# A three-layer CIN kernel: all seven K-tiles of layer 0 in rounded halves

**Profiler page.** The page is one execution under the profiler, slowest core; times in us unless marked ns, Lnnn a source line. Parts: engine busy times, 40 slices in busy tenths (PEclk is TensorE's granted clock), DMA queues, the critical chain, the costliest instruction groups (busy, mean ns, idle before and its releaser), DMA issues. The chain is left out here.

```text
span 1972.8 us, 35165 instructions
## 1 busy us (share of the span) xinstructions
PE 1953.4 (99%) x8656; PEld 1581.0 (80%) x8656; DVE 1729.1 (88%) x5948; ACT 1595.8 (81%) x5402; POOL 1786.8 (91%) x1118
## 2 busy tenths in 40 slices
PE   9999999999999999999999999999999999999997
PEld 5778888888888888888888888888888888888886
DVE  6988898888998888988889988889888899888898
ACT  5778888888888888888888878888888888787786
POOL 5999999999999999999999999999999999999887
PEclk9999999999999999999999999999999999999999
DMA  8221022210112110122101222102222012120000
GB/s 217 43 41 40 6 43 42 41 42 18 27 43 42 41 35 10 43 43 41 42 13 33 43 42 41 29 17 43 42 41 41 9 38 43 41 42 5 4 5 2
DMA packets 57694, 72.73 MB, mean 37 GB/s; under 512 B 18134, under 2 KB 27975, under 8 KB 57491
## 3 DMA queue, kind: packets, MB, share of 16 engines
q1 hardware_dynamic: 56031, 70.04, 16.9%
q10 hardware_dynamic: 1460, 0.46, 0.1%
HBM read 68.91 MB, written 1.57 MB: 36 GB/s over the span
## 5 line engine op out<-in xcount | busy, mean ns | idle before, releaser
L540 ACT ACTIVATE products<-inner,xrow 128x128 f32<-128x128 f32 x4985 | 1420.4, 372 | 329.6 <-PE inner L936 325.3
L753 DVE SCALAR_TENSOR_TENSOR w0t<-inner,xrow,w0t 128x128 f32<-128x128 f32 x4608 | 1300.5, 344 | 162.0 <-PE inner L936 152.4
L934 PE MATMUL inner<-wh,ph 128*128 128x512 f32 (+1 forms) x2560 | 1042.8, 407 | 1.4 <-ACT ph L525 1.3
L936 PE MATMUL inner<-wh,pl 128*128 128x512 f32 (+1 forms) x2560 | 987.4, 386 | 0.0
L935 PE MATMUL inner<-wl,ph 128*128 128x512 f32 (+1 forms) x2560 | 986.4, 385 | 0.0
L409 POOL TENSOR_TENSOR wide<-wide,products 128x1024 f32<-128x1024 f32 x383 | 887.6, 2318 | 108.2 <-ACT products L540 89.7
L934 PEld LDWEIGHTS inner<-wh,ph 128*128 128x128 f32 x2560 | 481.0, 188 | 119.3 <-DVE w0t L753 16.1
L935 PEld LDWEIGHTS inner<-wl,ph 128*128 128x128 f32 x2560 | 481.8, 188 | 110.8 <-issue 24.1
L936 PEld LDWEIGHTS inner<-wh,pl 128*128 128x128 f32 x2560 | 480.4, 188 | 93.4
L409 POOL TENSOR_TENSOR wide<-products 128x1024 f32<-128x1024 f32 x128 | 308.1, 2407 | 19.4 <-ACT products L540 19.2
L421 POOL TENSOR_TENSOR wide<-wide 128x512 f32<-128x512 f32 x128 | 166.3, 1300 | 9.9
(11 more groups left out here) (58 smaller groups left out, 839.8 us busy)
## 6 DMA issues: line engine op xcount, KB each, us to landing
x<-x SPq DMA_DIRECT2D x62, 546.0 KB
x<-x SPq DMA_DIRECT2D x31, 468.0 KB
xa<-x SPq DMA_DIRECT2D x96, 78.0 KB
xrow<-xr SPq DMA_DIRECT2D x64, 78.0 KB, 3.4
ws<-w SPq DMA_DIRECT2D x8, 512.0 KB, 11.2
out<-outb SPq DMA_DIRECT2D x96, 16.0 KB, 1.4
ws<-w SPq DMA_DIRECT2D x2, 448.0 KB, 13.4
x<-x SPq DMA_DIRECT2D x2, 234.0 KB
```

The lines of the kernel that those rows point to most:

```text
L540: ins = nc.scalar.activation(products[:, n % PRODUCT_SLOTS, cols], inner[POOL][n % ODD_SLOTS][:, cols], ACT.Copy, scale=xrow[layer - 1][:, ...
L753: ins = nc.vector.scalar_tensor_tensor(to, source, scalar, sum_, ALU.mult, ALU.add)
L934: nc.tensor.matmul(to, ph[k][:, rows], high, start=True, stop=False)
L936: nc.tensor.matmul(to, pl[k][:, rows], high, start=False, stop=True).then_inc(inner_ready[e], 1)
```

**Timings so far.**

| what | value |
|---|---|
| median of 3 runs (lowest to highest) | 1973.68 us (1972.74 to 1977.83) |
| profiled execution, its own time | 1974.9 us |
| profiled execution, its span | 1972.8 us |
| TensorE matmuls busy | 1953.4 us, 99% |
| GpSimd busy | 1786.8 us, 91% |
| VectorE busy | 1729.1 us, 88% |
| ScalarE busy | 1595.8 us, 81% |
| granted TensorE clock | 0.997 of full |

**Reference program.**

```python
prev = x
logit = []
for k in range(3):
    h = prev.shape[1]                       # 39, then 128, 128
    z = einsum('bmd,bhd->bdmh', x, prev).reshape(b, D, m * h)
    t = einsum('bdc,co->bdo', z, ws[k]) + bs[k]      # 128 units
    t = transpose(t, (0, 2, 1))
    t = t / sqrt(sum(t * t, axis=(-2, -1), keepdims=True))
    logit.append(t)
    prev = t
return sum(concatenate(logit, axis=1), axis=-1)
```

**Modification.** All seven K-tiles of layer 0 are made in rounded halves, from tile 4 on (before: four of seven, from tile 3 on). VectorE makes all seven products of such a tile, three of them near the end of the tile before (`NEXT_Z0_AT`) and four early in the next (`Z0_AT`); ScalarE rounds them, and GpSimd makes only the rests. The copy of the left operand into `acc0` (`left0`) moves from group 1 to group 34 of the tile before. The halves have one buffer each in place of two, and a semaphore, `halves_used`, tells when TensorE has read a K-tile of them. `LAYER0_AT` is closer together. Tiles 1 to 3 keep float32 matmuls and a split of the products between VectorE and GpSimd, with the products of tile 3 made by GpSimd in tile 1. One more dummy matmul stands at the start.

```diff
-LAYER0_AT = [10, 11, 12, 14, 15, 17, 19]
+LAYER0_AT = [10, 11, 12, 13, 15, 16, 17]
-Z0_DVE_AT = {8: 0, 14: 1, 20: 2, 26: 3}
+NEXT_Z0_AT = {134: 0, 141: 1, 148: 2}
+Z0_AT = {8: 3, 14: 4, 20: 5, 26: 6}
+SECOND_Z0_DVE_AT = {8: 0, 14: 1, 20: 2, 26: 3}
+NEXT_LEFT_AT = 34
-SPLIT0 = 4
-SPLIT0_FROM = 3
-Z0_POOL_AT = {(0, 3): 4, (2, 0): 5, (3, 0): 6}
+SPLIT0_FROM = 4
+FIRST_POOL = 4
-SECOND_Z0_POOL_AT = {(1, 3): (0,), (1, 4): (1, 4), (2, 0): (2, 5), (3, 0): (3, 6)}
-LOW_Z0_AT = {(1, 0): (0, 1), (1, 2): (2,), (1, 3): (3,)}
-HIGH_Z0_AT = {4: 0, 11: 1, 12: 2, 13: 3}
+THIRD_Z0_POOL_AT = {(1, 0): (0, 1), (1, 2): (2,), (1, 3): (3,), (1, 4): (4,), (2, 0): (5,), (3, 0): (6,)}
+LOW_Z0_AT = {(1, 0): (0, 1), (1, 2): (2,), (1, 3): (3,), (2, 0): (4,)}
+LATE_LOW_Z0_AT = {(0, 2): 5, (0, 3): 6}
+HIGH_Z0_AT = {12: 0, 13: 1, 15: 2, 17: 3, 19: 4, 35: 5, 38: 6}
...
-        zh = [sb(f"zh{b}", [128, SPLIT0, ROWS], f32r) for b in range(2)]
-        zl = [sb(f"zl{b}", [128, SPLIT0, ROWS], f32r) for b in range(2)]
+        zh = sb("zh", [128, K0, ROWS], f32r)
+        zl = sb("zl", [128, K0, ROWS], f32r)
...
+        def wait_used(eng, i, j):
+            if i > SPLIT0_FROM and j < K0 - 1:
+                eng.wait_ge(halves_used, (i - 1 - SPLIT0_FROM) * (K0 - 1) + j + 1)
+            if i > SPLIT0_FROM and j == K0 - 1:
+                eng.wait_ge(acc0_ready, i)
...
-                    if n == LEFT_AT and SPLIT0_FROM <= i + 2 < TILES:
-                        left0(i + 2)
+                    if n == LEFT_AT and i == 1:
+                        left0(2)
+                    if n == NEXT_LEFT_AT and SPLIT0_FROM <= i + 3 < TILES:
+                        left0(i + 3)
...
-                    if n in Z0_DVE_AT and SPLIT0_FROM <= i + 2 < TILES:
-                        z0_product(i + 2, Z0_DVE_AT[n])
+                    if n in SECOND_Z0_DVE_AT and i == 1:
+                        z0_product(2, SECOND_Z0_DVE_AT[n])
+                    if n in Z0_AT and SPLIT0_FROM <= i + 2 < TILES:
+                        z0_product(i + 2, Z0_AT[n])
+                    if n in NEXT_Z0_AT and SPLIT0_FROM <= i + 3 < TILES:
+                        z0_product(i + 3, NEXT_Z0_AT[n])
...
-                if i >= SPLIT0_FROM and j < SPLIT0:
+                if i >= SPLIT0_FROM:
                     pe.wait_ge(zl_ready, z0_low(i, j))
-                    pe.wait_ge(w0l_ready, 1)
-                    nc.tensor.matmul(acc0[:], w0h[0:p, j, :], zh[i % 2][0:p, j, :], start=first, stop=False)
-                    nc.tensor.matmul(acc0[:], w0l[0:p, j, :], zh[i % 2][0:p, j, :], start=False, stop=False)
-                    mm = nc.tensor.matmul(acc0[:], w0h[0:p, j, :], zl[i % 2][0:p, j, :], start=False, stop=last)
+                    pe.wait_ge(w0l_ready, 2)
+                    nc.tensor.matmul(acc0[:], w0h[0:p, j, :], zh[0:p, j, :], start=first, stop=False)
+                    nc.tensor.matmul(acc0[:], w0l[0:p, j, :], zh[0:p, j, :], start=False, stop=False)
+                    mm = nc.tensor.matmul(acc0[:], w0h[0:p, j, :], zl[0:p, j, :], start=False, stop=last)
+                    if not last:
+                        mm.then_inc(halves_used, 1)
...
-            keep_busy(1)
+            keep_busy(2)
```

More of the change, by code:

```diff
@@ L88 @@
 FIRST_LEFT_AT = 4
-SPLIT0 = 4
-SPLIT0_FROM = 3
-LAYER0_ORDER = [*range(SPLIT0, K0), *range(SPLIT0)]
-Z0_POOL_AT = {(0, 3): 4, (2, 0): 5, (3, 0): 6}
+SPLIT0_FROM = 4
+FIRST_POOL = 4
 FIRST_Z0_POOL_AT = {(0, 2): 4, (0, 3): 5, (0, 4): 6}
-SECOND_Z0_POOL_AT = {(1, 3): (0,), (1, 4): (1, 4), (2, 0): (2, 5), (3, 0): (3, 6)}
-LOW_Z0_AT = {(1, 0): (0, 1), (1, 2): (2,), (1, 3): (3,)}
-HIGH_Z0_AT = {4: 0, 11: 1, 12: 2, 13: 3}
+THIRD_Z0_POOL_AT = {(1, 0): (0, 1), (1, 2): (2,), (1, 3): (3,), (1, 4): (4,), (2, 0): (5,), (3, 0): (6,)}
+LOW_Z0_AT = {(1, 0): (0, 1), (1, 2): (2,), (1, 3): (3,), (2, 0): (4,)}
+LATE_LOW_Z0_AT = {(0, 2): 5, (0, 3): 6}
+HIGH_Z0_AT = {12: 0, 13: 1, 15: 2, 17: 3, 19: 4, 35: 5, 38: 6}
 HIGH_W0_AT, LOW_W0_AT = 22, 86
-assert sorted([*Z0_DVE_AT.values()]) == list(range(SPLIT0))
+assert [*NEXT_Z0_AT.values(), *Z0_AT.values()] == list(range(K0))
 FIRST_SPLIT = 4
@@ L104 @@
 FIRST_LOW1_AT = {69: 0, 99: 1}
-assert sorted([*Z0_DVE_AT.values(), *Z0_POOL_AT.values()]) == list(range(K0))
-assert [*Z0_POOL_AT.values()] == [*FIRST_Z0_POOL_AT.values()] == list(range(SPLIT0, K0))
-N_Z0 = (len(Z0_DVE_AT), len(Z0_POOL_AT))
+assert [*SECOND_Z0_DVE_AT.values(), *FIRST_Z0_POOL_AT.values()] == list(range(K0))
+N_Z0 = (len(SECOND_Z0_DVE_AT), len(FIRST_Z0_POOL_AT))
 def cin(nc, x2, xr, eye, w0a, w0b, w1, w2, b0, b1, b2, out):
@@ L157, in cin @@
         outb = sb("outb", [128, 3, TB])
-        zh = [sb(f"zh{b}", [128, SPLIT0, ROWS], f32r) for b in range(2)]
-        zl = [sb(f"zl{b}", [128, SPLIT0, ROWS], f32r) for b in range(2)]
-        w0h = sb("w0h", [128, SPLIT0, UNITS], f32r)
-        w0l = sb("w0l", [128, SPLIT0, UNITS], f32r)
+        zh = sb("zh", [128, K0, ROWS], f32r)
+        zl = sb("zl", [128, K0, ROWS], f32r)
+        w0h = sb("w0h", [128, K0, UNITS], f32r)
+        w0l = sb("w0l", [128, K0, UNITS], f32r)
         inner = [[bank(f"inner{e}_{n}") for n in range((EVEN_SLOTS, ODD_SLOTS)[e])] for e in (DVE, POOL)]
@@ L200, in cin @@
         zl_ready = sem("zl_ready")
+        halves_used = sem("halves_used")
         w0h_ready = sem("w0h_ready")
@@ L375, in z0_low, with left_no @@
         def z0_low(i, j):
-            return (i - SPLIT0_FROM) * SPLIT0 + j + 1
+            return (i - SPLIT0_FROM) * K0 + j + 1
+        def wait_used(eng, i, j):
[3 more added lines that the diff above has]
+                eng.wait_ge(acc0_ready, i)
+        def left_no(i):
+            return i if i < SPLIT0_FROM - 1 else i - 1
         def z0_count(e, i):
-            made = [K0, N_Z0[DVE], 0] if e == DVE else [0, N_Z0[POOL], K0]
-            return sum(made[:i]) + max(i - len(made), 0) * N_Z0[e]
+            made = [K0, N_Z0[DVE], N_Z0[DVE], 0] if e == DVE else [0, N_Z0[POOL], N_Z0[POOL], K0]
+            return sum(made[:i]) + (max(i - len(made), 0) * K0 if e == DVE else 0)
         def low_weights(eng, ops, e, k, n):
@@ L438, in z0_low_half @@
                 pool.wait_ge(zh_ready, z0_low(i, j))
-                pool.wait_ge(acc0_ready, i - 1)
-                nc.gpsimd.tensor_tensor(zl[i % 2][0:p, j, :], z[0:p, j, :], zh[i % 2][0:p, j, :].bitcast(f32),
+                wait_used(pool, i, j)
+                nc.gpsimd.tensor_tensor(zl[0:p, j, :], z[0:p, j, :], zh[0:p, j, :].bitcast(f32),
                                         ALU.subtract).then_inc(zl_ready, 1)
             def operand0(i, v, q):
-                if i == 0:
+                if i < SPLIT0_FROM - 2:
                     if (v, q) in FIRST_Z0_POOL_AT:
-                        z0_product(1, FIRST_Z0_POOL_AT[v, q])
-                    for j in SECOND_Z0_POOL_AT.get((v, q), ()):
-                        z0_product(2, j)
+                        z0_product(i + 1, FIRST_Z0_POOL_AT[v, q])
+                    if i == 1:
+                        for j in THIRD_Z0_POOL_AT.get((v, q), ()):
+                            z0_product(3, j)
                 elif i + 2 < TILES:
@@ L452, in operand0 @@
                         z0_low_half(i + 2, j)
-                    if (v, q) in Z0_POOL_AT:
-                        z0_product(i + 2, Z0_POOL_AT[v, q])
+                if SPLIT0_FROM <= i + 1 < TILES and (v, q) in LATE_LOW_Z0_AT:
+                    z0_low_half(i + 1, LATE_LOW_Z0_AT[v, q])
             def tile(i, last=False):
@@ L504, in left0 @@
                 wait_left(act, i)
-                act.wait_ge(pl_ready[0], max(i - 1, 1))
+                act.wait_ge(pl_ready[0], left_no(i))
                 act.wait_ge(z0_ready[DVE], z0_count(DVE, i))
@@ L514, in z0_high_half @@
                 act.wait_ge(z0_ready[DVE], z0_count(DVE, i) + j + 1)
-                act.wait_ge(acc0_ready, i - 1)
-                nc.scalar.activation(zh[i % 2][0:p, j, :], x0[i % 2][0:p, j, :], ACT.Copy).then_inc(zh_ready, 1)
+                wait_used(act, i, j)
+                nc.scalar.activation(zh[0:p, j, :], x0[i % 2][0:p, j, :], ACT.Copy).then_inc(zh_ready, 1)
             def w0_high_half():
-                p = PER_K * FIELDS
                 act.wait_ge(w0_summed, 2)
-                nc.scalar.activation(w0h[0:p, :, :], w0s[0:p, 0:SPLIT0, :], ACT.Copy).then_inc(w0h_ready, 1)
+                for p, a, b in ((PER_K * FIELDS, 0, K0 - 1), (LAST_K0, K0 - 1, K0)):
+                    nc.scalar.activation(w0h[0:p, a:b, :], w0s[0:p, a:b, :], ACT.Copy).then_inc(w0h_ready, 1)
             def high0(i):
@@ L763, in z0_product @@
             def z0_product(i, j):
-                dve.wait_ge(xa_ready, max(i - 1, 1))
+                dve.wait_ge(xa_ready, left_no(i))
                 wait_x0(dve, i)
@@ L769, in w0_low_half @@
             def w0_low_half():
[L771 to L774, removed]
+                dve.wait_ge(w0h_ready, 2)
+                for p, a, b in ((PER_K * FIELDS, 0, K0 - 1), (LAST_K0, K0 - 1, K0)):
```

(22 more changed lines are left out.)

**After the run.** Run time went up by 1.5%.

The changed kernel takes 2004.12 us (median of 4 runs, 2003.55 to 2006.84), the kernel before 1973.21 us beside it: 1.0153 times as long, 95% interval 1.014 to 1.0166. That is 30.9 us slower.

A forecast was written before the change was run, and what follows sets the result against it. The prediction took TensorE to bound the kernel: 13.6 us saved in layer 0, less some 6 us of stall from VectorE's lag, leaves about 8 us, so 1966 us, range 1959 to 1981.

The forecast's parts named there:

- TensorE bounds the kernel: From 120 to 1800 us TensorE shows next to no gap, so a saving there counts in full unless another engine delays it.
- layer 0 in halves: On TensorE, a K-tile takes 0.92 us in place of 1.09; 80 more K-tiles in halves save 13.6 us.
- Three products: Moved from GpSimd to VectorE late in the tile, 1.8 us in all; 0.86 us idle around the turn absorbs part.
- the lag carried on: About 0.9 us of VectorE lag enters the first quarter; 0.2 to 0.3 us a tile stalls TensorE, some 6 us.
- The strongest way to the other side: First quarter: bank lead already used up, all 0.9 us of lag stalls, about 1985 us; chance of over 0.3% slower 0.20.
- ScalarE's copies: Three more copies, where layer 0 delays TensorE anyway or near the tile's end, should cost little; no size given.
- GpSimd's swap: On GpSimd, three products a tile are replaced by three subtractions of the same length.

**Why the prediction was wrong.**

The main cause of the slowdown: the three products moved to VectorE late in the tile make it lag, and TensorE, which has no time to spare, stalls for want of a free bank, 1.16 us a tile. With those three products made one column wide and all else of the change left in, the kernel took 1974.7 us, 1.0001 times the kernel before; with them whole it takes 2004.1 us.

A tile is 40 groups of matmuls, 0 to 39, and its turn is groups 38 and 39 and the next tile's 0 and 1. TensorE's lead is the number of groups it can go ahead before it needs a bank that VectorE has yet to read.

- **TensorE bounds the kernel, and layer 0 in halves saves 0.17 us a K-tile, 0.5 us a tile, 13.6 us in all.** The mechanism held, the size was off. The 0.17 us came from one K-tile in halves of tile 2 with 0.92 us; in tiles 5 to 28 that stretch took 0.94 us before, so that a K-tile saves 0.15 us. The four that were in halves already take about 0.03 us longer each after the change. The stretch of layer 0 is 0.30 us shorter, so 8.4 us over 28 tiles.
- **Three products add 0.60 us each to VectorE, and idle time around the turn takes up about half.** Held for the 0.60 us; the idle time is used up, and VectorE works without a gap from the products into the stall. With the square of layer 0 moved out of the way (the fifth point) 1.00 us of the 1.8 us came back as a stall at the turn, so about half was taken up.
- **Of the lag carried on, only 0.2 to 0.3 us a tile comes back as a stall.** This is the step that failed. It rested on no row; the stall was 1.16 us a tile, some 32 us over 28 tiles, and alone more than the whole gain. With the square moved it was still 1.00 us, no less than the 0.9 us of lag that the prediction had worked out. The argument counted on a lead of nearly three groups. At the turn groups 37, 39 and 1 share a bank, and TensorE leads by two; it stops there, ahead of group 39, before the first quarter of the next tile is reached.
- **The strongest way to the other side: all the lag becomes a stall in the first quarter, 1985 us.** The right mechanism, at the second place where the lead runs out. With the three banks going round in turn across the tiles, so that the lead is three there too, the stall left groups 38 and 39 and came back as 0.87 us in groups 2 to 9; the kernel took 2000.4 us. With that and the square of the next point moved too, it took 1985.2 us, still slower than before.
- **ScalarE's copies cost little.** The sum had no term for them, and one of them has a part in 0.27 us a tile, 7.6 us in all. The copies do not cause the turn's stall, but the one at group 19 stands ahead of the square of layer 0; VectorE waits 0.84 us for that square and TensorE 0.27 us at group 21. With the square moved to group 18, ahead of that copy, the 0.27 us were gone, the turn's stall fell by 0.16 us, and the kernel took 1992.2 us. How much of the delay is the copy's own 0.52 us, and how much the shorter group 19, was not tried.
- **GpSimd's swap costs nothing.** Held: a rest takes 1302 ns where a product took 1300 ns, and TensorE's waits for GpSimd's sums come to 1.1 us over the whole run.

The sum with measured terms: 28 x (1.16 + 0.27 - 0.30) = 31.6 us slower, against 30.9 measured.

The Trainium skill, Perfetto Trace Analysis, "Identifying the Most-Contended Engine", says that matmul busy time is a poor measure of how near TensorE is to its limit. The trace agrees: matmul busy time rose from 1953.4 to 1969.3 us, though layer 0 became 0.30 us a tile shorter, so part of the stall counts as busy. The same page, "Optimization Strategy", says that the most-contended engine can change over time. Here VectorE is busy for 88% of the whole span, but for all of the 7.4 us from 696.00 to 703.41 us in a tile.

**What to carry to other kernels.**

Work moved to an engine with idle time is free only if that idle time lies in the same stretch: VectorE had about 7 us a tile to spare (53.3 of 60.4 us busy), but 5 us of that lay in the stretch of layer 0 (14.1 of 19.1 us busy), where the products could not stand because their operand's bank was in use. Take the slack from windows of a few microseconds, and the number of buffers from the table of slots at each step, its wrap-around above all: a rotation of three over 40 groups had a lead of two at the turn of the tile, ahead of groups 39 and 1. When a stall goes away by giving one more buffer, look for it at the next place where the lead runs out before counting the gain.

**What the runs showed of the hardware.**

A matmul of 512 columns in halves started 0.227 us after the one before it in group 8, ahead of layer 0 (1.36 us for six). In the changed kernel it took 0.234 us in groups 16 and 17, which hold a K-tile of layer 0 in halves (2.11 us for nine), and still 0.233 us in group 18 behind them, without layer 0 (1.40 us for six). In the kernel before, with such groups further apart, the figures were 0.229 us in groups 15 and 17 (2.06 for nine) and 0.230 us in groups 16 and 18 (1.38 for six). The granted clock was 1.00 in all of these stretches. The slower pace is part of what the gain of layer 0 fell short by, 0.2 us a tile; why it differs was not tried.
